# Fetching quantised weights during attention in a two-part layer, with the buffers laid out in the order they come free

## The diff under test

The buffers of attention are allocated in another order: the small ones and `st_s` and `xqF` no longer share their place with anything, and the rest stand in the order in which attention is done with them. The gate weights then lie over buffers that are free when the last sweep's projections are done, the up weights over those that are free when the last weight is quantised, the down weights over those that are free at the end. The planner puts six fetches of gate weights (with x of tiles 0 and 1) and six of up weights into the queue's order, 12 us of plan time apart. The waits of all engines between the parts are replaced by waits at the instructions that need them, and x of tile 2 is fetched ahead of the down weights.

```diff
@@ make_plan
+    n_gu = 2 + 2 * NJT
+    n_q = n_gu + 2 * 2 * NCC
...
                 if j[0] == "QT":
                     spev.append((t + d, ("qs", nev)))
                     done[("sto", qjobs[nev])] = t + d + 4.
+                    m = qjobs[nev]
+                    if m == n_gu - 1 or m == n_q - 1:
+                        for i in range(6):
+                            spev.append((max(t, at("ev", job_of[("G3", NS - 1)])) + d + 4. + 12. * i,
+                                         ("wg" if m == n_gu - 1 else "wu", i)))
@@ buffers: sb for the whole program, sba for attention alone
+        maskT = sb("maskT", [128, 128], BF16)
...
+        st_s = sb("st_s", [128, 2, C], BF16)
+        xqF = sb("xqF", [128, 2, NCC, 128], BF16)
             w_qkT = sba("w_qkT", [128, NCC, 1152], BF16)
             w_vT = sba("w_vT", [128, NCC, 64], BF16)
             xnlT = sba("xnlT", [128, NCC, 512], BF16)
             x_t = sba("x_t", [128, 2, C])
             xnl_t = sba("xnl_t", [128, 2, C], BF16)
+            sqb = sba("sqb", [128, 9, 512], BF16)
             qv = sba("qv", [128, 2, 2048])
             qt = sba("qt", [128, 2048])
             qc = sba("qc", [128, 2048], BF16)
             qo = sba("qo", [128, 2, 2048], BF16)
+            stg = sba("stg", [128, 2, 8, 128], BF16)
             qm = sba("qm", [128, 4, 128])
+            AOn = sba("AOn", [128, 2, NCC, 512], BF16)
+            w_oT = sba("w_oT", [128, NCC, C], BF16)
+            ot = sba("ot", [128, 2, C])
+            rb = sba("rb", [128, 512])
+            KT2 = sba("KT2", [128, T], BF16)
+            VhX = sba("VhX", [128, NT, 192], BF16)
+            QT = sba("QT", [128, 2, 8, 512], BF16)
+            expb = sba("expb", [128, NB, 2, 512], BF16)
@@ sync
+            def load_gu(name, i):
+                j0, nj = units[i]
+                if i == 0:
+                    sp.wait_ge(bg_ve, job_of[("G3", NS - 1)] + 1)
+                    n = 2 + 2 * NJT
+                    if name == "wu":
+                        n = len(qjobs)
+                        sp.wait_ge(bg_ve, job_of_qs[n - 1] + 1)
+                    for b in range(2):
+                        sp.wait_ge(o_q[b], 16 * ((n + 1 - b) // 2))
+                    if name == "wg":
+                        for t in range(2):
+                            sp.dma_start(out=xqF[:, t, :, :],
+                                         in_=xqT_s[t]).then_inc(d_xqF[t], 16)
+                dst, src = (wg_sb, wqgT_s) if name == "wg" else (wu_sb, wquT_s)
+                sp.dma_start(out=dst[:, j0:j0 + nj, :, :],
+                             in_=src[:, j0:j0 + nj, :, :]).then_inc(d_wgu[i], 16)
...
+                elif it[0] in ("wg", "wu"):
+                    load_gu(it[0], it[1])
...
-            NQ = len(qjobs)
-            sp.wait_ge(bg_ve, len(jobs))
-            sp.wait_ge(st_ve, NT)
-            sp.wait_ge(pv_pe, NE)
-            for i in range(2):
-                sp.wait_ge(o_q[i], 16 * ((NQ + 1 - i) // 2))
-                sp.wait_ge(o_s[i], 16 * NT // 2)
...
-            load_xq(0)
-            for i, (j0, nj) in enumerate(units):
-                sp.dma_start(out=wg_sb[:, j0:j0 + nj, :, :],
-                             in_=wqgT_s[:, j0:j0 + nj, :, :]).then_inc(d_wgu[i], 16)
-                sp.dma_start(out=wu_sb[:, j0:j0 + nj, :, :],
-                             in_=wquT_s[:, j0:j0 + nj, :, :]).then_inc(d_wgu[i], 16)
-            load_xq(1)
+            sp.wait_ge(qk_pe, NE)
+            sp.wait_ge(pv_pe, NE)
+            load_xv(2)
+            sp.wait_ge(bg_ve, len(jobs))
+            sp.wait_ge(aon_ve, 8 * NS)
+            sp.wait_ge(st_ve, NT)
             sp.dma_start(out=wd_sb[:], in_=wqdT_s[:, :, :, :]).then_inc(d_wd, 16)
+            for i in range(2):
+                sp.wait_ge(o_s[i], 16 * NT // 2)
             load_xs(0)
-            load_xv(2)
@@ vector, before the feed-forward part
-            ve.wait_ge(bg_pe, len(jobs))
-            for i in range(2):
-                ve.wait_ge(o_q[i], 16 * ((NQ + 1 - i) // 2))
-                ve.wait_ge(o_s[i], 16 * NT // 2)
@@ scalar, before the feed-forward part
-            ac.wait_ge(bg_ve, len(jobs))
-            ac.wait_ge(st_ve, NT)
-            for i in range(2):
-                ac.wait_ge(o_q[i], 16 * ((NQ + 1 - i) // 2))
-                ac.wait_ge(o_s[i], 16 * NT // 2)
@@ tensor
-            pe.wait_ge(bg_ve, len(jobs))
-            pe.wait_ge(st_ve, NT)
@@ gate_up
                 if t == 0:
                     pe.wait_ge(d_wgu[i], 32)
+                    pe.wait_ge(ex_ac, NE)
@@ h_tr
-                if gi > 0:
+                if gi == 0:
+                    pe.wait_ge(bg_ve, len(jobs))
+                else:
                     pe.wait_ge(ht_ac, gi)
@@ down
                 if t == 0:
                     pe.wait_ge(d_wd, 16)
+                    pe.wait_ge(aon_ve, 8 * NS)
```

More of the change, by code:

```diff
@@ L469, in build_nc @@
         dnp = ps_o[:, 0:2, :]
+        maskT = sb("maskT", [128, 128], BF16)
+        blk2 = sb("blk2", [128, 2], BF16)
+        onesb = sb("onesb", [128, 128], BF16)
+        scol = sb("scol", [128, 1])
+        brow = sb("brow", [128, 9])
+        bq = sb("bq", [128, 8])
+        bkv = sb("bkv", [128, 1])
+        bk2 = sb("bk2", [128, 1])
+        bvrep = sb("bvrep", [128, 64])
+        k2run = sb("k2run", [128, 1])
+        gm = sb("gm", [128, 9])
+        gmb = sb("gmb", [128, 9], BF16)
+        gv = sb("gv", [16, 1])
+        dg = sb("dg", [16, 9], BF16)
+        gb = sb("gb", [128, 9])
+        gp = sb("gp", [128, 8])
+        gl = sb("gl", [128, 8])
+        nbias = sb("nbias", [128, 2, 8])
+        xlv = sb("xlv", [128, 4])
+        Asc = sb("Asc", [128, NT])
+        bn6 = sb("bn6", [128, 2, 6])
+        obn = sb("obn", [128, 2, 6])
+        omv = sb("omv", [128, 2, 2])
+        olv = sb("olv", [128, 1])
+        ors = sb("ors", [128, 2])
+        lnog = sb("lnog", [128, C])
+        lnob = sb("lnob", [128, C])
+        st_s = sb("st_s", [128, 2, C], BF16)
+        xqF = sb("xqF", [128, 2, NCC, 128], BF16)
         with ExitStack() as stA:
@@ L474, in sba @@
                 return stA.enter_context(nc.sbuf_tensor(name, shape, dt))
[L475 to L501, removed]
             w_qkT = sba("w_qkT", [128, NCC, 1152], BF16)
             w_vT = sba("w_vT", [128, NCC, 64], BF16)
[L504 to L507, removed]
             xnlT = sba("xnlT", [128, NCC, 512], BF16)
[L509 to L512, removed]
             x_t = sba("x_t", [128, 2, C])
             xnl_t = sba("xnl_t", [128, 2, C], BF16)
-            ot = sba("ot", [128, 2, C])
-            st_s = sba("st_s", [128, 2, C], BF16)
+            sqb = sba("sqb", [128, 9, 512], BF16)
             qv = sba("qv", [128, 2, 2048])
@@ L520, in build_nc @@
             qo = sba("qo", [128, 2, 2048], BF16)
+            stg = sba("stg", [128, 2, 8, 128], BF16)
             qm = sba("qm", [128, 4, 128])
-            stg = sba("stg", [128, 2, 8, 128], BF16)
+            AOn = sba("AOn", [128, 2, NCC, 512], BF16)
[6 more added lines that the diff above has]
+            expb = sba("expb", [128, NB, 2, 512], BF16)
         lnrep = AOn[:].rearrange("p a b c -> p (a b c)").bitcast(F32)
@@ L530, in build_nc @@
         wd_sb = sb("wd_sb", [128, NCC, NJT, 128], BF16)
-        xqF = sb("xqF", [128, 2, NCC, 128], BF16)
         hg = sb("hg", [128, 2, JH])
@@ L740, in _ @@
                     rows(lnob[:], lnob_d, d_lno)
-            NQ = len(qjobs)
-            sp.wait_ge(bg_ve, len(jobs))
-            sp.wait_ge(st_ve, NT)
-            sp.wait_ge(pv_pe, NE)
-            for i in range(2):
-                sp.wait_ge(o_q[i], 16 * ((NQ + 1 - i) // 2))
-                sp.wait_ge(o_s[i], 16 * NT // 2)
-            def load_xq(t):
-                sp.dma_start(out=xqF[:, t, :, :], in_=xqT_s[t]).then_inc(d_xqF[t], 16)
             def load_xv(t):
```

## What the kernel has to compute

```python
# per core: x is 4096 x 1024; 16 heads of 64, one shared key/value head; J = 2816
xn  = layernorm(x)
a   = layernorm(xn) * ln_g + ln_b
q, k, v = a @ w_q.T, *split(a @ w_kv.T)
s   = softmax(causal(q k^T)) v           # 16 heads
s   = layernorm(s @ w_out.T) * lno_g + lno_b
# feed-forward on the same xn; Q = blockwise FP4 (16 values a block) quantise + dequantise
h   = silu(Q(xn) @ Q(w_gate).T) * (Q(xn) @ Q(w_up).T)
g   = silu(Q(h) @ Q(w_down).T)
out = x + s * g
```

## The kernel as it stood

| | before |
|---|---|
| time, median of 3 runs | 2744.2 us (2743.21 to 2846.34) |
| profiled execution, time | 2743.62 us |
| span of its slowest core | 2742.1 us (all cores 2730.1 to 2742.1) |
| TensorE busy | 2375.5 us (87%) |
| VectorE busy | 2030.6 us (74%) |
| ScalarE busy | 1765.6 us (64%) |
| TensorE busy, 1500 to 1560 us | 32.91 of 60 us |
| TensorE busy, 1560 to 1700 us | 84.04 of 140 us |

### One profiled run, no edit

The page is one execution under the profiler, slowest core; times in us unless marked ns, Lnnn a source line. Parts: engine busy times, 40 slices in busy tenths (PEclk is TensorE's granted clock), DMA queues, the critical chain, the costliest instruction groups (busy, mean ns, idle before and its releaser), DMA issues.

```text
span 2742.1 us, 41512 instructions; the slowest of 8 cores (2730.1 to 2742.1 us)
## 1 busy us (share of the span) xinstructions
PE 2375.5 (87%) x13128; PEld 996.5 (36%) x13128; DVE 2030.6 (74%) x2364; ACT 1765.6 (64%) x2148; POOL 4.2 (0%) x20
## 2 busy tenths in 40 slices
PE   2898989899899899989888539999999999999997
PEld 1443333233233233323222114444444444444443
DVE  5688785774956963897950338888888888888885
ACT  0557889999899899999999224444444444444442
POOL 0000000000000000000000000000000000000000
PEclk9898999999999999999999869999999999999998
DMA  7312120110211210221210351111111111111111
GB/s 155 115 55 66 36 89 17 66 59 25 90 38 47 78 32 9 78 88 48 86 42 1 123 180 35 57 57 50 54 54 51 52 55 55 52 54 54 54 47 46
DMA packets 53358, 167.85 MB, mean 61 GB/s; under 512 B 6304, under 2 KB 10400, under 8 KB 52000
## 3 DMA queue, kind: packets, MB, share of 16 engines
q1 hardware_dynamic: 52704, 165.17, 19.2%
q10 hardware_dynamic: 448, 0.03, 0.0%
HBM read 122.19 MB, written 42.99 MB: 60 GB/s over the span
## 4 chain that ended last, share of the span: by engine, by line
PE 45%; DVE 28%; issue 14%; ACT 9%; DMA 3%; SPq 1%; DVEq 1%; ACTq 0%
PE ps_o L1455 8%; PE ps_o L1399 7%; PE ps_o L1457 6%; PE ps_a L1438 5%; PE ps_b L1438 4%; ACT expb L1228 4%; DVE hu L1088 4%; DVE hg L1086 4%; PE ps_b L1486 3%; PE ps_b L1489 3%; PE ps_a L1489 2%; PE ps_a L1486 2%; DVE hq L1113 2%; DVE hm L1075 2%; DVE hg L1100 2%
## 5 line engine op out<-in xcount | busy, mean ns | idle before, releaser
L1228 ACT ACTIVATE expb<-ps_a,nbias 128x1024 bf16<-128x1024 f32 x576 | 621.0, 1078 | 78.9 <-PE ps_a L1438 38.0
L1228 ACT ACTIVATE expb<-ps_b,nbias 128x1024 bf16<-128x1024 f32 (+1 forms) x576 | 593.9, 1031 | 46.1 <-PE ps_b L1438 17.5
L1455 PE MATMUL ps_o<-expb,VhX 128*128 128x512 bf16 (+3 forms) x1152 | 441.6, 384 | 7.4 <-DVE AOn L957 3.6
L1457 PE MATMUL ps_o<-expb,VhX 128*128 128x512 bf16 (+3 forms) x1152 | 433.3, 378 | 0.0
L1486 PE MATMUL ps_b<-wg_sb,xqF 128*128 128x512 bf16 (+1 forms) x768 | 299.6, 390 | 38.4 <-ACT hu L1277 37.5
L1520 PE MATMUL ps_o<-wd_sb,hqT 128*128 128x512 bf16 x1408 | 311.1, 381 | 1.6 <-ACT hqT L1285 1.6
L1486 PE MATMUL ps_a<-wg_sb,xqF 128*128 128x512 bf16 (+1 forms) x768 | 279.4, 364 | 26.3 <-DMA wu_sb<-wquT_s 26.3
L1489 PE MATMUL ps_b<-wu_sb,xqF 128*128 128x512 bf16 (+1 forms) x768 | 295.9, 386 | 0.0
L1489 PE MATMUL ps_a<-wu_sb,xqF 128*128 128x512 bf16 (+1 forms) x768 | 279.3, 364 | 0.0
L1438 PE MATMUL ps_b<-QT,KT 64*128 64x512 bf16 (+2 forms) x1152 | 218.8, 374 | 60.8 <-ACT expb L1228 54.1
L1438 PE MATMUL ps_a<-QT,KT 64*128 64x512 bf16 (+1 forms) x1152 | 226.2, 386 | 36.5 <-ACT expb L1228 28.7
(11 more groups left out here) (135 smaller groups left out, 3473.2 us busy)
## 6 DMA issues: line engine op xcount, KB each, us to landing
x_t<-L_attn_x SPq DMA_DIRECT2D x32, 512.0 KB, 4.4
xr<-L_attn_x SPq DMA_DIRECT2D x32, 512.0 KB, 4.4
out<-g_sb SPq DMA_DIRECT2D x32, 512.0 KB, 3.0
xv<-L_attn_x SPq DMA_DIRECT2D x30, 512.0 KB, 3.5
qv<-L_ffn_w_gate SPq DMA_DIRECT2D x22, 512.0 KB, 3.6
qv<-L_ffn_w_up SPq DMA_DIRECT2D x22, 512.0 KB, 3.5
qv<-L_ffn_w_down SPq DMA_DIRECT2D x16, 704.0 KB, 4.3
s_s<-st_s SPq DMA_DIRECT2D x32, 256.0 KB, 2.0
```

What stands on the lines that cost most here:

```text
L1228: ac.activation(expb[:, e % NB, :, j0:512], simp[:, :, j0:512], AF.Exp, bias=nbias[:, s % 2, w:w + 1]).then_inc(ex_ac, 1)
L1455: pe.matmul(ao0[:, j0:512], VhX[:, k, 0:128], expb[:, e % NB, 0, j0:512], start=(k == 0), stop=(k == kvmax - 1), skip_group_check=True)
L1457: pe.matmul(ao1[:, j0:512], VhX[:, k, 64:192], expb[:, e % NB, 1, j0:512], start=(k == 0), stop=(k == kvmax - 1), skip_group_check=True).t ...
```

## Timing with the edit

New time over old: 0.9778, so faster.

| | before | after |
|---|---|---|
| time, median | 2745.85 us (5 runs) | 2686.03 us (5 runs) |
| profiled execution, span of the slowest core | 2742.1 us | 2682.2 us |
| spans of all cores | 2730.1 to 2742.1 us | 2676.4 to 2682.2 us |

The ratio of the times is 0.9778, with a 95% interval of 0.9763 to 0.9792: 2.2% faster.

The account below looks back on a forecast made before the run. At the seam between attention and feed-forward a string of waits, no engine, was the limit; the fourth unit starts at about 1555.9 instead of 1615.32 us, so 2744 - 59.5 = 2684 us, 2675 to 2694 in 8 of 10 cases.

Parts of the forecast that it names:

- wait of 24.06 us: TensorE idle after the output projection until the first gate and up weights land; 24.06 us, to go with earlier fetches.
- wait of 37.45 us: TensorE idle after three units, behind ScalarE, whose x tile queued behind the 5632 KB down weights; 37.45 us.
- the seam: Stretch between attention and the feed-forward part, where no engine is the limit but a string of waits.
- The chain left behind: After attention: layer norms, vector nmr at 1549.26 us, table load, evictions and x tile; fourth unit at about 1555.9 us.
- 59.4 us earlier: Start of the fourth feed-forward unit on TensorE: about 1555.9 us instead of 1615.32.
- the 3.5 us assumed: Time for the x tile to land, asked for at about 1550 us after attention's last store, so 1553.5 us.
- The table load: ScalarE loads its table after the vector nmr and before evicting unit 0; 1.28 us.
- The down weights as a possible new wait: Asked for at about 1550 us, landing by 1594, needed about 1600 us; they should not hold anything.
- strongest way to a slower kernel: In-order queue holds quantised stores and loads behind new waits, quantisation slips past attention's end, to about 2755 us; slower 0.03.
- nothing after the seam changes its rate: In the rest of the kernel, rates stay as they were, so the gain stays to the end.
- the 2684 us forecast: Time of the whole changed kernel: 2744 - 59.5 = 2684 us, 2675 to 2694 in 8 of 10 cases.

## Review

### Why the prediction was right

The main cause of the 60 us: the 11 MB of gate and up weights no longer pass between the end of attention and the first token tiles, and the small tile of x, which lay behind them and behind the down weights in the one queue, now goes ahead of the down weights. The stretch from the last attention product to the end of token tile 0 fell from 152.0 to 93.35 us, mean of the eight cores, and that 58.6 us is the difference of the times (2745.85 less 2686.03, 59.8 us) to within 1.2 us.

- **The two waits and what they were for.** The prediction read TensorE's wait of 24.06 us as one for the first weights and its wait of 37.45 us as one for an x tile behind the down weights. Both readings held when each was taken away alone: in the kernel before with the x tile alone moved to the front, the stretch shrank by 30.4 us, the second wait went and the first stayed, at 25.57 us; with the gate and up weights fetched early and the x tile left behind the down weights, it shrank by 39.7 us and ScalarE still waited 20.87 us for the x tile. The two gains add up to 70 us and not to 58.6, because an x tile behind the down weights comes earlier once the other weights are gone from in front of them: ScalarE waited 42.19 us for it in the kernel before.
- **Why the transfers could not be hidden in the seam.** In the kernel before, the core's queues moved 294 GB/s from 1550 to 1580 us and 339 GB/s from 1580 to 1610 us, at 0.91 and 0.99 of their time busy. So the queues had next to no idle time left there: another order can take away the wait for the x tile, which won 30.4 us, but not the wait for the weights themselves; those need another time. The Trainium skill (HBM Reference, Specifications (TRN2)) gives about 358 GB/s as the share of a core when both cores of a memory domain stream; the trace's 339 GB/s, on one core while the others loaded too, is 5% below that.
- **The chain left behind.** The prediction let the seam end in VectorE's layer norms, the table load and the x tile, and put the fourth unit 59.4 us earlier. Measured from the end of attention on the slowest core it started 39.2 us after it (1561.82 against 1522.6 us) where it had started 97.3 us after it (1615.32 against 1518.0 us): 58.1 us earlier. Most of the 1.3 us that are missing is the x tile, asked for at 1554.80 us and used at 1559.43, so 4.6 us instead of the 3.5 us assumed. The third unit added little: after 6.60 us without work TensorE ran it at a granted clock of 0.50 (its lower level, 1.2 GHz), with products 0.32 us apart until 1561.44 us instead of the 0.16 us of the sixth unit, but it ended only 0.2 us after ScalarE had evicted the second unit (1561.63 us), for which the fourth had to wait in any case.
- **What the chain still holds.** Two of its links look like an order of work rather than a need. VectorE makes the vector nmr, 0.18 us of work, only after the last layer norms, and ScalarE waits for it before it evicts the first unit, which does not read it. The x tile is asked for behind the last four stores of attention (1538.50 to 1554.64 us), although its own waits are for the last attention products, which end at 1522.6 us. No run moved either of them, so what they are worth is not shown.
- **The table load.** It stood in the chain at 1.28 us, and took 1.28 us. The Trainium skill (ScalarE: Activation LUTs, What ACT_TABLE_LOAD costs) gives about 1283 ns for the load; the trace agrees.
- **The down weights as a possible new wait.** The prediction had them land by 1594 us at the latest and put the need for them at about 1600 us. They landed 21.3 us after their issue at 1555.34 us, so at about 1577 us, and nothing waited for them: the first down product started at 1606.48 us.
- **The fetches during attention.** The prediction's strongest way to a slower kernel was that the fetches stall the one queue and with it the quantisation. That did not come. Attention ended at 1517.9 us on average with the fetches in it and at 1516.1 us with the same layout and the fetches back in the seam, and two other kernels with early fetches ended it at 1516.6 and 1515.0 us. The gate weights went out from 1177 to 1239 us, some 12 us apart as planned; the up weights went out in one burst, 4.17 us of issues at 1420.81 us, right behind the last quantised store.
- **The rest of the kernel.** That nothing after the seam changes its rate held: 1069.2 us before and 1068.1 us after. On the slowest core alone attention ended 4.6 us later and the rest was 5.8 us shorter, which nearly cancel; neither is a pattern over the cores. That the time came within some 2 us of the 2684 us forecast owes something to this luck. The fall of the seam, 58.6 us against the 59.4 us forecast, does not.
- **What the parts were worth.** With the common waits put back the kernel took 2696.84 us. They cost 4.3 us by the first transposes of the quantised activations; what was lost behind those went in part with a lower granted clock on six of the eight cores, and no run shows whether the waits had a share in that. With the weights back in the seam, but the new buffer order, the split waits and the x tile in front kept, the kernel took 2710.52 us. So the order of the buffers does nothing by itself; it makes the early fetch possible.

### What to carry to other kernels

Where two parts of a program meet, list what the second part must load and ask of each transfer when its buffer is really free: allocate the first part's buffers in the order in which they come free, so that the second part's weights can be fetched while an engine, not the queue, is the limit. Then order what must stay in the seam by who needs it first: one 512 KB tile behind 5632 KB of weights that are needed 45 us later cost 19 us in the changed kernel, and moving it to the front of the kernel before, one line, won 30 us. To size such a change, take away the waits one by one in the chain and look for the chain that the change leaves alone; the sum of the waits (61.5 us here) is only an upper bound.

### What the runs showed of the hardware that was not expected

Token tiles of the same work have a few set lengths, and in the three tiles shown they go with TensorE's granted clock. From one `g_sb` activation to the next it takes 33.3, 34.6 to 35.3 or about 36.2 to 36.6 us on the slowest core, in both kernels. Three tiles of the kernel before, in the view of stretches (stretch, its length, busy time of PE, PEld, DVE, ACT and POOL, granted clock, DMA share, GB/s):

```profile
2086.70:2123.10 36.40, 33.09 (x172) 16.28 (x170) 29.98 (x29) 15.13 (x20) 0.00 (x0) 0.91 0.15 52
...
2123.30:2158.40 35.10, 31.87 (x171) 15.87 (x169) 30.53 (x29) 15.11 (x20) 0.00 (x0) 0.95 0.17 53
...
2193.10:2226.30 33.20, 30.25 (x172) 15.20 (x170) 30.30 (x29) 15.19 (x20) 0.00 (x0) 1.00 0.17 56
```

Instructions and the busy time of VectorE and ScalarE are the same; the granted clock is 0.91, 0.95 and 1.00. In the longest of the three TensorE falls to its lower level, 1.2 GHz (granted clock 0.50 from 2101.5 to 2106.1 us), after 3.31 us without work, and then starts eleven products 0.43 us apart (2101.49 to 2105.76 us) instead of 0.22. So a single core can gain or lose several us in a part that nobody touched (5.8 us on the slowest core here), and an effect of 4 us is better read from a stretch between two marks, on all cores, than from the whole time.

A granted clock between the two levels showed as well. With the common waits put back, six of the eight cores ran at 0.81 from 1630 to 1740 us while cores 2 and 3 had 0.98 and 0.97; on core 7 the 128x512 products at 0.81 stood 0.26 us apart, where 0.22 is their distance at 1.00. In the kernel before with the x tile moved to the front, cores 6 and 7 had 0.81 from 1650 to 1750 us. No run shows what sets it off.
